# Maxima and minima of the second chunk's groups: begun eight slots later, caught up by one extra group every third slot

## The edit

The loop of VectorE asks maxima_at(n) which groups to take in slot n. In slots 32 to 41 it takes none. In slots 42 to 65 it takes one, and in every third of them two; group 63 is taken in slot 65, and from slot 66 on it is group n-2 again. As group 32, the first of its chunk, has no operation, seven pairs of operations leave slots 35 to 41, and slots 45, 48, 51, 54, 57, 60 and 63 hold one pair more. The operations themselves, their number, their order among each other and the semaphores stay.

```diff
+    def maxima_at(n):
+
+        def due(p):
+            return HCH + p + (p + 2) // 3
+
+        p = n - HCH - 10
+        if p < 0:
+            return range(0)
+        if p < 24:
+            return range(due(p), due(p + 1))
+        return range(n - 2, min(n - 1, NS))
 
     def grow(c, s):
 
@@
         for n in range(NSLOT):
             if n < NS:
                 dequant(n)
-            if HCH + 2 <= n <= NS + 1:
-                maxmin(n - 2)
+            for m in maxima_at(n):
+                maxmin(m)
             if 3 <= n < HCH + 3:
                 row_peaks(n - 3)
             if 1 <= n <= NS:
```

## The program it belongs to

```python
def act_quant(x):                      # one scale per token
    scale = 127.0 / jnp.clip(jnp.max(jnp.abs(x), axis=-1, keepdims=True), 1e-05)
    return jnp.clip(jnp.round(x * scale), -128, 127) / scale

def bit_linear(x, w):                  # w: ternary, one scale per matrix
    return jnp.einsum('bsd,hd->bsh', act_quant(x), weight_quant(w))

def ffn(x, w1, conv_w, conv_b, w2):    # D_MODEL 1024, D_HIDDEN 4096
    h = bit_linear(x, w1)
    h = depthwise_conv1d(h.transpose(0, 2, 1), conv_w, conv_b)   # 3 taps along the tokens
    h = h.transpose(0, 2, 1)
    h = silu(h)
    return bit_linear(h, w2)

x = layernorm(x + attention(x))        # X: (16, 2048, 1024)
x = layernorm(x + ffn(x))
```

## The kernel as it stood

| | |
|---|---|
| median of the runs | 1515.23 us (1513.13 to 1516.34) |
| the profiled execution's own time | 1496.74 us |
| its span, slowest core (core 5) | 1495.1 us (cores: 1480.8 to 1495.1) |
| PE busy | 1431.3 us (96%) |
| DVE busy | 1149.4 us (77%) |
| ACT busy | 956.7 us (64%) |
| POOL busy | 635.5 us (43%) |
| running maximum L1017, x210 | 104.3 us, mean 497 ns |
| running minimum L1019, x210 | 89.5 us, mean 426 ns |
| chain that ended last | PE 71%, DMA 9%, DVE 7%, issue 5%, ACT 3%, POOL 3% |

### Profiler output for the unedited kernel

How to read it: one execution, slowest core, us unless ns; L and a number is a source line. 1 busy time by engine, 2 the same in 40 slices (tenths; PEclk the granted TensorE clock), 3 DMA queues, 4 the chain that set the end, 5 groups by cost and what they waited for, 6 DMA issues and landing times.

```text
span 1495.1 us, 29206 instructions; the slowest of 8 cores (1480.8 to 1495.1 us)
## 1 busy us (share of the span) xinstructions
PE 1431.3 (96%) x7350; PEld 664.5 (44%) x7350; DVE 1149.4 (77%) x2057; ACT 956.7 (64%) x1428; POOL 635.5 (43%) x1068
## 2 busy tenths in 40 slices
PE   5899999989999999989999999999999999999996
PEld 2444444444444454434444444444444444444444
DVE  1047767647886867899998898898898898898853
ACT  0224544427776538977777777777777777777652
POOL 7001121111111216666666566566566566555311
PEclk9889999999999999999999999999999999999998
DMA  9966788856776771011130130120130120100111
GB/s 131 163 179 207 246 276 251 261 170 230 289 285 229 259 186 61 15 23 50 44 78 29 44 78 30 48 74 29 53 68 29 57 65 30 57 30 29 57 71 43
DMA packets 83671, 170.32 MB, mean 114 GB/s; under 512 B 39040, under 2 KB 41376, under 8 KB 83504
## 3 DMA queue, kind: packets, MB, share of 16 engines
q1 hardware_dynamic: 67056, 128.57, 27.0%
q0 software_dynamic: 16448, 39.87, 11.2%
HBM read 132.72 MB, written 41.96 MB: 117 GB/s over the span
## 4 chain that ended last, share of the span: by engine, by line
PE 71%; DMA 9%; DVE 7%; issue 5%; ACT 3%; POOL 3%; SPq 1%; DVEq 0%; POOLq 0%; ACTq 0%
PE scores L731 27%; PE bank L663 24%; PE scores L524 5%; PE bank L500 5%; DMA STA<-w1t 4%; PE bank L488 4%; PE bank L549 3%; DMA STA<-w2t 2%; POOL F_y L1431 2%; DMA WqB<-wq 1%; DVE misc L878 1%; DVE F_y L991 1%; ACT F_g L1279 1%; ACT F_z L1267 1%; DVE XQ L893 1%
## 5 line engine op out<-in xcount | busy, mean ns | idle before, releaser
L663 PE MATMUL bank<-F_xq,W1q 128*128 128x512 bf16 (+1 forms) x2048 | 484.3, 380 | 0.4 <-DVE XS L859 0.4
L731 PE MATMUL scores<-W2q,F_g 128*128 128x512 fp8e4 x1984 | 464.0, 379 | 5.1 <-ACT F_g L1288 5.1
L1431 POOL TENSOR_TENSOR F_y<-F_y,F_z 128x512 f32<-128x512 f32 (+1 forms) x256 | 348.3, 1361 | 251.5 <-ACT F_z L1267 250.7
L663 PEld LDWEIGHTS bank<-F_xq,W1q 128*128 128x128 fp8e4 x2048 | 199.0, 98 | 237.6 <-issue 7.6
L731 PEld LDWEIGHTS scores<-W2q,F_g 128*128 128x128 bf16 x1984 | 193.6, 98 | 240.6 <-issue 8.5
L1259 ACT ACTIVATE F_y<-F_hs,cols 128x512 f32<-128x512 f32 x256 | 184.5, 721 | 144.1 <-DVE F_hs L982 134.7
L982 DVE TENSOR_TENSOR F_hs<-bank,F_m 128x512 f32<-128x512 f32 (+1 forms) x256 | 174.9, 684 | 66.4 <-PE bank L663 53.7
L1279 ACT ACTIVATE F_g<-F_y,cols 128x512 bf16<-128x512 f32 x256 | 184.2, 719 | 26.2 <-DVE F_y L991 25.8
L991 DVE SCALAR_TENSOR_TENSOR F_y<-F_hs,cols,F_y 128x512 f32<-128x512 f32 (+1 forms) x256 | 190.5, 744 | 12.3 <-POOL F_y L1431 11.2
L1075 DVE TENSOR_TENSOR F_u<-F_g,F_sbc 128x512 int8<-128x512 bf16 x256 | 190.6, 748 | 1.4 <-ACT F_sbc L1295 1.4
L1288 ACT CAST F_g<-F_u 128x512 bf16<-128x512 int8 x256 | 154.7, 605 | 45.9 <-DVE F_u L1075 45.2
(11 more groups left out here) (140 smaller groups left out, 1441.7 us busy)
## 6 DMA issues: line engine op xcount, KB each, us to landing
STA<-w1t SPq DMA_DIRECT2D x48, 512.0 KB, 7.4
STA<-w2t SPq DMA_DIRECT2D x44, 512.0 KB, 7.4
XS<-x SPq DMA_DIRECT2D x32, 512.0 KB, 4.8
s_xln<-XS POOLq DMA_DIRECT2D x32, 512.0 KB, 5.1
F_xt<-s_xln SPq DMA_DIRECT2D x32, 512.0 KB, 3.3
out<-F_xt SPq DMA_DIRECT2D x31, 512.0 KB, 2.7
XT<-xt POOLq DMA_DIRECT2D x32, 256.0 KB, 16.9
s_xq<-XQ POOLq DMA_DIRECT2D x32, 256.0 KB, 4.9
```

Of the source, the lines that this page charges most:

```text
L663: mm = pe.matmul(out=B[4 + (n + 2) % 3][:, 0:w], lhsT=W1q[:, e8, s * 128:(s + 1) * 128], rhs=F_xq[c % 2][:, e8, 512 - w:512], start=(e8 == ...
L731: mm = pe.matmul(out=B[2 * (j % 2) + h][:], lhsT=F_g[:, grow(c, cs), t * 128:(t + 1) * 128], rhs=W2q[:, cs, h * 512:(h + 1) * 512], start= ...
L1431: pool.tensor_tensor(out=y, in0=y, in1=F_z[n % 2][:, a:512], op=ALU.add).then_inc(tap0_done, 1)
```

## On the chip

Change in run time: +0.39%.

Measured side by side on the same chip, the changed kernel took 1499.78 us (median) and the kernel before 1496.62 us. The medians are over all executions; over those that no lowered clock disturbed, the ratio is 1.0039 with a 95% interval of 1.0026 to 1.0051: about 5.9 us slower. Carried to the 1515.23 us of before that is 1521.1 us, outside the predicted range of 1511.5 to 1517.3 us.

What follows compares the result with a forecast made beforehand. VectorE and ScalarE bound it until 657.92 us, then TensorE, with VectorE nearly full. A shift of 1.7 us (1.3 + 0.4) less 0.7 us for waits gave 1.0 us faster: 1514.2 us, range 1511.5 to 1517.3 us.

Steps and rivals of the forecast that it cites:

- The early gain: Before the second feed-forward product: of 2.2 us about 0.9 us is held back, first W2 step about 1.3 us earlier.
- the catch-up: VectorE, 690 to 750 us: five extra pairs (3.4 us) just fit 3.5 us idle; 0.7 us off for waits.
- The scale chain: TensorE idles 4.68 us for it (F_diag); the pair ahead delays it by about 0.4 us, which the change gains.
- The prediction's case for slower: Each extra pair costs 1.10 us, 5.5 against 3.5 us slack, so VectorE bounds; about 1517.5 us; slower 0.11.

Runs made afterwards that it cites:

- the late half of the change alone: Kernel before, with seven extra maximum/minimum pairs added as repetitions in slots 45, 48, ... 63, early pairs kept; ratio 1.0047 [1.0029, 1.0065] to the kernel before.

## Afterwards

### Why the prediction was wrong

**The main cause of the 0.39%.** The seven maximum/minimum pairs that were put into slots 45 to 63 made VectorE the bound of slots 42 to 65, which grew from 85.20 to 93.29 us, while the slots they had left shrank by only 1.78 us (17.58 to 15.80). More than half of what the pairs cost is not their own work: they shift quantisations, maxima and one tap into GpSimd's add, and those operations become longer by 6.3 us in sum, beside 4.8 us of pairs; 3.0 us of the 11.1 went into idle time. With the late half of the change alone the kernel was 0.47% slower (interval 0.29 to 0.65%) and these slots took 93.25 us; with the seven early pairs simply left out it was 0.15% faster (interval from 0.35% faster to 0.05% slower) and they took 85.22 us.

**The early gain: the number was near, by luck.** The prediction put the first W2 step 1.3 us earlier behind the scale matmul: of 2.2 us that the pairs and a wait took there, ScalarE and GpSimd would hold back 0.9 us. The step came 1.39 us earlier (12.76 to 11.37 us), but not by that route. The first quantisation started only 0.34 us earlier behind the scale matmul (10.16 to 9.82 us), as the tap ahead of it now waited 1.33 us for GpSimd's add: about 1.9 of the 2.2 us were held back. The other 1.06 us came because the quantisation took 0.69 us where it had taken 1.75 us. It had started 0.15 us into GpSimd's add (655.32 against 655.17 us), and now starts 0.28 us ahead of it. The add before:

```profile
655.17 1.35 POOL L1431 TENSOR_TENSOR F_y<-F_y,F_z 128x512 f32<-128x512 f32 x1 [0.39 <-ACT F_z L1267]
```

Tap, quantisation and add after the change:

```profile
650.89 0.75 DVE L1003 SCALAR_TENSOR_TENSOR F_y<-F_hs,cols,F_y 128x512 f32<-128x512 f32 x1 [1.33 <-POOL F_y L1443]
651.56 0.69 DVE L1087 TENSOR_TENSOR F_u<-F_g,F_sbc 128x512 int8<-128x512 bf16 x1
651.84 1.53 POOL L1443 TENSOR_TENSOR F_y<-F_y,F_z 128x512 f32<-128x512 f32 x1 [0.80 <-ACT F_z L1279]
```

With the seven early pairs simply left out, the first quantisation again took 0.68 us and the step came 11.34 us behind the matmul (651.59 to 662.93 us). So what made the catch-up dear, which operation meets the add, also made most of this early gain.

**The scale chain: mis-sized, and small.** The prediction gave 0.4 us for the pair ahead of the chain. From slot 35's multiply to the scale matmul the kernel before takes 5.09 us (640.07 to 645.16) and the changed one 4.99 us (636.75 to 641.74): a gain of 0.1 us. The tap did start 0.48 us earlier behind that multiply (1.87 to 1.39 us), but the clip behind it, of four columns, lasted longer and ended with GpSimd's add (the add ends at 640.38 us after the change and at 643.81 us before). Clip and add, after the change:

```profile
639.20 1.21 DVE L1057 TENSOR_SCALAR F_clip<-F_amax 128x4 f32<-128x4 f32 x1
```

```profile
639.12 1.26 POOL L1443 TENSOR_TENSOR F_y<-F_y,F_z 128x512 f32<-128x512 f32 x1 [0.83 <-ACT F_z L1279]
```

and the clip before:

```profile
642.99 0.85 DVE L1045 TENSOR_SCALAR F_clip<-F_amax 128x4 f32<-128x4 f32 x1
```

**The catch-up: this step failed.** The prediction set five of the seven pairs, at 0.67 us each (3.4 us), against 3.5 us of VectorE's idle time, found that they just fit, and took off 0.7 us for waits. The other two pairs, of slots 45 and 48, stood at nothing in its sum, though it had read that VectorE was busy 26.78 of 28 us there. Measured, slots 49 to 65 with the five pairs grew by 7.23 us (57.62 to 64.85) and slots 42 to 48 with the two by 0.86 us (27.58 to 28.44), 8.09 us in all where the sum had 0.7. The idle time was read rightly, and most of it was used up. But 0.67 us is what a pair lasts; in this place a pair cost 1.6 us ((8.09 + 3.02) / 7). The prediction's case for slower did use a longer form, 1.10 us for each pair, and came to 1517.5 us. It put the length on the inserted pairs, whereas most of it falls on other operations that they shift: the quantisations of slots 51, 57 and 60 went from 0.68 to 1.76 us each, the tap of slot 48 from 0.74 to 1.75 us. Of the second pairs only that of slot 63 was long itself (its maximum took 1.50 us). Behind the long tap of slot 48 TensorE waited 1.26 us for its quantised group, where it had waited 0.47 us.

**Where the length comes from.** In slots 42 to 65 of the changed kernel 22 maxima, quantisations and taps, all with both inputs in SBUF, started while GpSimd's add ran, and each ended 0.27 to 0.56 us after the add. One quantisation started 0.41 us into an add and took 1.76 us; before, in the same slot, it started 0.46 us ahead of the add and took 0.68 us. The 16 others that started during an add, multiplies out of PSUM above all, kept their length (the multiplies 0.63 to 0.68 us). With GpSimd's add cut to 64 of its 512 columns in these slots, the added length in the changed kernel fell from 16.5 to 1.9 us and all 31 pairs fitted into 84.65 us; the kernel was then 0.21% faster than the kernel before (interval 0.04 to 0.39%). With the same cut in the kernel before the slots took 84.09 us, so seven pairs cost 0.56 us there. The Trainium skill, SBUF — State Buffer, section "Who interferes with whom", says that a VectorE instruction with two inputs in SBUF contends with a GpSimd instruction that reads SBUF, and that the order of issue decides which of the two is blocked. The trace agrees on the order, by the quantisation that was long behind the add's start and short ahead of it, and on who is hit: maximum and quantisation, with both inputs in SBUF, had means of 628 and 1030 ns in these slots, against 416 and 761 ns with the short add, while the multiply, which reads one input from PSUM, kept 673 and 683 ns.

**Place or amount?** Both count. With the second pair issued last in its slot, these slots took 90.41 instead of 93.29 us with the same work, so 2.9 of the 8.09 us hang on the place in the slot; the kernel was 0.24% slower instead of 0.39%, with intervals that overlap. Whether some other place for the seven pairs costs nothing was not tried; 4.8 us of work against 4.7 us of idle time leave no room for added length.

### What to carry to other kernels

Work that is moved to a later stretch has to be set against the room of the engine there, in the form that its operations take there: read from the rows how often the same operation comes short and long, and which operation stands behind the new one. Where two engines hold each other up, inserting a short operation shifts every later one against the other engine's work: here a shift of 0.87 us, from 0.46 us ahead of the add to 0.41 us behind its start, turned a 0.68 us operation into 1.76 us. In this stretch TensorE and VectorE were both above 94% busy (84.51 and 80.48 of 85.20 us), and it had no slack to lend, although VectorE's few idle microseconds nearly added up to the work. And a forecast that comes out near needs the same look at the rows as one that misses: the early gain had the right size for another reason than the one given.

### What the runs showed of the hardware

- A clip of four columns on VectorE took 1.21 us in the changed kernel and 0.85 us in the kernel before; in both it ended 0.03 us after GpSimd's add did (640.41 against 640.38 us, 643.84 against 643.81 us). The shortest of the eight clips in either kernel took 0.17 us, so even so small an operation was held until the add's end.
- Row statistics (BATCH_NORM_STATS2, one input) that started 0.13 us into an add took 0.68 us, as they do in the other slots, where a quantisation (two inputs in SBUF) took 1.75 to 1.77 us inside an add.
- The pattern repeats almost exactly. In slots 42 to 65, kernels with the same pairs in the same slots took 85.20 and 85.22 us, or 93.29 and 93.25 us, with 14 and 14, or 21 and 21 long operations, though their earlier slots differed by 1.8 us.
- In slot 51 a second pair right behind the first started 0.11 us after the minimum before it had ended (693.59 to 693.70 us); within a pair the minimum starts 0.08 us before the maximum ends (693.70 + 0.42 against 694.04 us). The second pair reads the first one's results and waits for them; the minimum of a pair does not need its maximum.
